# Window attention: softmax sums per pair of blocks over 128 columns, with the inverse spread by one product for either side

## The edit

The marks get a column layout by pair: one product now sums 128 columns (two neighbouring blocks) into 128 columns of `sums`, and there are four of them for a window in place of eight. Each sum is written twice, to two sets of 16 rows. The reciprocal and its two parts are taken over 128 columns in place of 64. The spread then makes two products for each part, one for the left and one for the right block of the pairs: 32 products over 64 columns in place of 16.

```diff
-        proj, marks = sb("proj", [P, P]), sb("sum_marks", [P, 2, SB, 2 * C])
-        spread, eye16 = sb("spread", [P, WPH, P], F16), sb("eye", [P, P], BF16)
+        proj, marks = sb("proj", [P, P]), sb("sum_marks", [P, 2, PAIRS, 2 * C])
+        spread, eye16 = sb("spread", [P, WPH, 2, P], F16), sb("eye", [P, P], BF16)
...
-        inv, inv_parts = sb("inv", [P, TOK]), sb("inv_parts", [P, 2, TOK], F16)
+        inv, inv_parts = sb("inv", [P, 2 * TOK]), sb("inv_parts", [P, 2, 2 * TOK], F16)
...
                 for j in range(WPH):
-                    for part in range(2):
-                        last = nc.tensor.matmul(misc[1][:, j * TOK:(j + 1) * TOK], spread[:, j, :], inv_parts[:, part, :],
-                                                start=(part == 0), stop=(part == 1))
+                    for side in range(2):
+                        for part in range(2):
+                            last = nc.tensor.matmul(misc[1][:, j * TOK:(j + 1) * TOK], spread[:, j, side, :],
+                                                    inv_parts[:, part, side * TOK:(side + 1) * TOK],
+                                                    start=(side == part == 0), stop=(side == part == 1))
...
-                for g in range(SB):
+                for p in range(PAIRS):
                     for t in range(4):
-                        last = nc.tensor.matmul(sums[2 * C * t:2 * C * (t + 1), 0:TOK], marks[:, second, g, :],
-                                                block_of(quad, t)[:, g * TOK:(g + 1) * TOK],
-                                                start=(second == 0 and g == 0), stop=(second == 1 and g == SB - 1))
+                        last = nc.tensor.matmul(sums[2 * C * t:2 * C * (t + 1), 0:P], marks[:, second, p, :],
+                                                block_of(quad, t)[:, p * P:(p + 1) * P],
+                                                start=(second == 0 and p == 0), stop=(second == 1 and p == PAIRS - 1))
...
-                nc.vector.reciprocal(inv[:, :], sums[:, 0:TOK]).then_inc(inv_whole, 1)
+                nc.vector.reciprocal(inv[:, :], sums[:, 0:P]).then_inc(inv_whole, 1)
...
-    for g in range(SB):
+    for p in range(PAIRS):
         for h in range(HEADS):
             for second in range(2):
-                at = second * SB * HEADS + g * HEADS + h
-                sum_marks[h * TOK:(h + 1) * TOK, second, g, at] = 1.0
+                at = (second * PAIRS + p) * HEADS + h
+                sum_marks[h * TOK:(h + 1) * TOK, second, p, [at, C + at]] = 1.0
                 for t in range(4):
-                    spread[2 * C * t + at, 4 * second + t, g * C + h * HD:g * C + (h + 1) * HD] = 1.0
+                    for side in range(2):
+                        c0 = (2 * p + side) * C + h * HD
+                        spread[2 * C * t + at, 4 * second + t, side, c0:c0 + HD] = 1.0
```

More of the change, by code:

```diff
@@ L1415 @@
     column = lambda v: np.tile(v.reshape(-1), P // v.size)
-    sum_marks = np.zeros((P, 2, SB, 2 * C), np.float32)
-    spread = np.zeros((P, WPH, P), np.float16)
-    for g in range(SB):
+    sum_marks = np.zeros((P, 2, PAIRS, 2 * C), np.float32)
+    spread = np.zeros((P, WPH, 2, P), np.float16)
+    for p in range(PAIRS):
         for h in range(HEADS):
             for second in range(2):
-                at = second * SB * HEADS + g * HEADS + h
-                sum_marks[h * TOK:(h + 1) * TOK, second, g, at] = 1.0
+                at = (second * PAIRS + p) * HEADS + h
+                sum_marks[h * TOK:(h + 1) * TOK, second, p, [at, C + at]] = 1.0
                 for t in range(4):
-                    spread[2 * C * t + at, 4 * second + t, g * C + h * HD:g * C + (h + 1) * HD] = 1.0
+                    for side in range(2):
+                        c0 = (2 * p + side) * C + h * HD
+                        spread[2 * C * t + at, 4 * second + t, side, c0:c0 + HD] = 1.0
     top_rows = np.zeros((P, 3 * HEADS), np.float32)
```

## The program it belongs to

```python
qkv = (win @ qkv_w.T + qkv_b).reshape(B_, N, 3, HEADS, hd).transpose(2, 0, 3, 1, 4)
q, k, v = (qkv[0] * hd ** (-0.5), qkv[1], qkv[2])
attn = softmax(einsum('bhnd,bhmd->bhnm', q, k), axis=-1)      # N = 64 tokens
out = einsum('bhnm,bhmd->bhnd', attn, v)
out = out.transpose(0, 2, 1, 3).reshape(B_, N, Cc) @ proj_w.T + proj_b
```

## Where the time went without the edit

| | before |
|---|---|
| median of 3 runs | 8471.33 us (8462.7 to 8475.82) |
| the profiled execution, its own time | 8498.01 us |
| its span in the trace | 8496.3 us |
| TensorE (PE) busy, whole span | 7542.2 us (89%), 134642 products |
| VectorE (DVE) busy, whole span | 4493.8 us (53%) |
| ScalarE (ACT) busy, whole span | 4439.8 us (52%) |
| products of `add_up` (L636) | 872.1 to 4510.7 us, 32768 records |
| PE busy from 1000 to 4500 us | 3089.01 us of 3500 |
| DVE and ACT busy there | 2326.64 and 1953.58 us |
| TensorE's granted clock there | 0.97 of full speed |

### One profiled run, no edit

How to read it: one execution, slowest core, us unless ns; L and a number is a source line. 1 busy time by engine, 2 the same in 40 slices (tenths; PEclk the granted TensorE clock), 3 DMA queues, 4 the chain that set the end, 5 groups by cost and what they waited for, 6 DMA issues and landing times. The chain is left out here.

```text
span 8496.3 us, 312301 instructions
## 1 busy us (share of the span) xinstructions
PE 7542.2 (89%) x134642; PEld 3836.1 (45%) x134642; DVE 4493.8 (53%) x5241; ACT 4439.8 (52%) x4967; POOL 1522.9 (18%) x2467
## 2 busy tenths in 40 slices
PE   5996888888888888888888999799989999888886
PEld 2442666666666666666663222233333333223232
DVE  2444766666666666666663333355545555344343
ACT  3553555555555555555555666444434444455554
POOL 1434111011111111111012444200000000122222
PEclk9997999999999999999999999999999999999998
DMA  9996444444444444444444666544444554466665
GB/s 262 275 283 171 143 134 132 132 134 133 135 134 132 131 132 132 135 133 132 130 133 120 156 156 155 136 154 155 157 144 144 156 155 157 139 178 182 173 178 155
DMA packets 1115583, 1318.45 MB, mean 155 GB/s; under 512 B 180176, under 2 KB 915152, under 8 KB 1098096
## 3 DMA queue, kind: packets, MB, share of 16 engines
q1 hardware_dynamic: 942064, 881.98, 37.4%
q0 software_dynamic: 135552, 402.80, 14.9%
q10 hardware_dynamic: 36864, 16.79, 0.9%
HBM read 688.88 MB, written 557.06 MB: 147 GB/s over the span
## 5 line engine op out<-in xcount | busy, mean ns | idle before, releaser
L708 ACT ACTIVATE at_probs<-at_ps_t 128x1024 f32<-128x1024 f32 x1024 | 1049.5, 1025 | 1405.0 <-PE at_ps_t L604 1403.5
L777 DVE TENSOR_REDUCE at_top<-at_ps_s 128x16 bf16<-128x1024 f32 x1024 | 1258.5, 1229 | 708.9 <-PE at_ps_s L588 697.3
L1044 PE MATMUL layer_ps<-layer_x_parts,layer_taps 128*128 128x512 f16 x4644 | 1179.6, 397 | 256.8 <-DVE layer_x_parts L1261 234.7
L1044 PE MATMUL layer_ps<-layer_h_parts,layer_taps 128*128 128x512 f16 x4644 | 1115.5, 381 | 12.4 <-DVE layer_y L1281 12.4
L1267 DVE TENSOR_TENSOR layer_h_parts<-layer_hidden,layer_h_parts 128x2048 f16<-128x2048 f32 (+1 forms) x195 | 443.8, 2276 | 950.4 <-ACT layer_h_parts L1232 950.4
L1220 ACT ACTIVATE layer_hidden<-layer_ps,layer_bias 128x2048 f32<-128x2048 f32 (+1 forms) x195 | 383.0, 1964 | 965.0 <-PE layer_ps L1044 965.0
L1044 PEld LDWEIGHTS layer_ps<-layer_x_parts,layer_taps 128*128 128x128 f16 x4644 | 425.1, 99 | 961.5 <-issue 342.6
L604 PE MATMUL at_ps_t<-at_qs,at_ks 98*64 98x128 f16 x16384 | 683.5, 226 | 102.6 <-issue 101.9
L1261 DVE TENSOR_TENSOR layer_x_parts<-layer_x,layer_x_parts 128x2176 f16<-128x2176 f32 (+1 forms) x195 | 468.5, 2402 | 578.4 <-ACT layer_x_parts L1212 578.3
L636 PE MATMUL at_ps_sums<-at_probs,at_sum_marks 128*32 128x64 f32 x32768 | 640.0, 223 | 116.0 <-issue 114.2
L935 ACT ACTIVATE mlp_hid<-mlp_ps,b 128x1024 f32<-128x1024 f32 x512 | 569.5, 1113 | 293.7 <-PE mlp_ps L907 293.3
(11 more groups left out here) (106 smaller groups left out, 9513.0 us busy)
## 6 DMA issues: line engine op xcount, KB each, us to landing
layer_x<-y SPq DMA_DIRECT2D x128, 1088.0 KB, 6.4
qk_scratch<-at_qk SPq DMA_DIRECT2D x256, 512.0 KB, 3.1
y<-layer_y POOLq DMA_DIRECT2D x248, 512.0 KB, 7.6
at_ks<-qk_scratch SPq DMA_DIRECT2D x3072, 32.0 KB
at_qs<-qk_scratch SPq DMA_DIRECT2D x1536, 64.0 KB
pos_x<-in_x SPq DMA_DIRECT2D x512, 128.0 KB, 9.1
y<-pos_y POOLq DMA_DIRECT2D x512, 128.0 KB, 6.9
at_x<-y SPq DMA_DIRECT2D x128, 512.0 KB, 4.6
```

Of the source, the lines that this page charges most:

```text
L708: nc.scalar.activation(probs[i % NPROBS][:, :, :], scores_t[:, :, :], ACT.Exp).then_inc(probs_ready, 1)
L777: nc.vector.tensor_reduce(top[half][:, :, w:w + 4].rearrange("q (h p) w -> q p w h", h=HEADS)[:, p:p + 2], scores[:, :, :].rearrange("q b ...
L1044: last = nc.tensor.matmul(out[:, t, :], taps[:, wpart, t // 2, shift, :], src[:, bank_slots(t, shift), part, 2:2 + QW], start=(shift == 0 ...
```

## Forecast, written ahead of the run

TensorE was taken to set the pace in the attention stage. Sums -25, spread +143, inverse +115 and issue gaps -125 us sum to +108 us, giving 8578 us, between 8490 and 8690 (slower 0.78).

## Measured

Run time went up by 1.3%.

| | before | after |
|---|---|---|
| median | 8471.22 us (8462.7 to 8475.82) | 8581.14 us (8580.0 to 8582.12) |
| ratio, with its 95% interval | | 1.0131 (1.0113 to 1.0148) |
| span of the profiled execution | 8496.3 us | 8578.9 us |
| instructions in it | 312301 | 287725 |

The account below looks back on a forecast made before the run.

Parts of the forecast that it names:

- TensorE sets the pace, so what lengthens its stream or makes it wait is paid in full: Attention stage: TensorE is busy 3089 of 3500 us, VectorE and ScalarE have slack; lengthening or waiting is paid 256 times.
- The sums are limited by columns, not by the number of products: Sums calls: the columns streamed stay the same, so only 0.05 us is saved on each of 512 calls, -25 us.
- The longer spread costs 143 us: Spread on TensorE: 32 products in place of 16, priced at 0.56 us more for each of 256 calls, +143 us.
- The inverse costs 115 us: Reciprocal and splits over 128 columns: +0.6 us, mostly exposed as TensorE's wait, 256 x 0.45 = +115 us.
- Fewer gaps, 125 us, with help from the new waits: TensorE's issue gaps: fewer products mean fewer gaps, and the new waits let issue time catch up, -125 us.
- The way to a faster kernel: Rival: sums limited by product count, or gaps nearly vanish; 0.2 us off each sums call, 300 us of gaps: 8330 us; faster 0.16.

## Review

### Why the prediction was right in its sum, and where its terms were off

**The main cause.** The change makes TensorE's own order longer in two places, and TensorE sets the pace of the attention. Sixteen more spread products a call cost 118 us of its busy time over 256 calls (162.3 to 280.7 us), and its wait for the inverse rose by 151 us (60.1 to 211.4). Against these 269 us stand about 190 us that the wider sums give back: 52 us of the sums' own busy time, 34 us of that of the weighing and the scores, and 106 us of issue gaps, idle time for which the profile names no wait (332.5 to 226.4). What is left, 77 us, is nearly all of the 82.6 us by which the profiled span grew; the medians differ by 110 us (8471 to 8581 us), as the profiled execution of the kernel before ran 27 us above its median. With one part alone, the longer spread took 1.8% more time than the kernel before, the longer inverse 1.1% more, and the wider sums 2.3% less.

**"TensorE sets the pace, so what lengthens its stream or makes it wait is paid in full": right by the medians.** With the 16 further products alone the kernel took 8594 us against 8434, 160 us more, where the products' busy time rose by 125. With the inverse over 128 columns alone it took 8531 us, 97 us more, where the wait rose by 106. The traces give less, 91 and 35 us; but the one of the kernel before is of an execution 64 us longer than the median beside these runs. With the spread moved behind the weighing in the changed kernel the wait fell from 211.4 to 1.8 us, and the time from 1.013 to 0.987 of the kernel before.

**"The sums are limited by columns, not by the number of products": right for an unbroken call.** Sixteen products of 128 columns (32 records) take 1.01 us, where 32 of 64 columns took 1.03. But this prices only calls that run without a break. From the start of a call to the start of the next group it took 1.41 us on average before and 1.12 us after, read off the timeline from 1000 to 4200 us, and the breaks are in the difference.

**"The longer spread costs 143 us": a little too much.** The 16 further products cost 0.46 us a call, not the 0.56 us of the first sixteen: 118 us.

**"The inverse costs 115 us": too little.** The chain grew by 0.50 us (the reciprocal from 555 to 953 ns, the two parts from 195 to 226 and 225 to 293), less than the 0.6 us estimated. But the wait grew by 0.59 us a call (151 us / 256), more than the chain. With the sums alone the wait rose from 60.1 to 90.8 us while the inverse stayed as it was, which fits gaps that had covered it and are gone. The step that failed is to price the exposed part from the kernel before, with its gaps in place.

**"Fewer gaps, 125 us, with help from the new waits": near in size, wrong in its reason.** The gaps fell by 106 us. With the sums alone, where the inverse stays short, they fell by more, from 332.5 to 129 us, and the kernel took 8231 us against 8434. The spans of these two traces lie 84 us further apart than the medians, so of the 203 us by which the gaps fell some 120 at least are due to the wider sums. So the smaller number of sums products takes them away without any help, and the other parts bring some back. Nor do the new waits hold gaps off in the changed kernel: with its spread moved behind the weighing the wait is gone, and the gaps are 190 us, not more than the 226 there were. With the longer spread alone there were 331 us of gaps. With the longer inverse alone there were 275, so that its wait may cover some there, but the difference to 332.5 is within the 64 us by which the trace of before is long.

**The way to a faster kernel was half right.** As its strongest rival the prediction had the gaps nearly vanish with the sums' products, and about 8330 us. Where the sums are changed alone, most of them go in the traces (332.5 to 129 us), and that kernel is 203 us faster, where the prediction had granted the sums and the gaps 150 us together. In the whole change the spread and the wait outweigh it.

**So that the sum came so close is in part luck.** The predicted 8578 us and the measured 8581 us agree closer than the terms do: the spread was priced 25 us too high, the inverse 36 us too low, and what the sums and the gaps give back some 40 us too low (150 against 192 us). The terms as measured give +77 us and not the +108 of the prediction; the rest of the measured 110 is mostly the 27 us by which the profiled execution of the kernel before lay above its median.

**What stays open.** With the three parts measured one at a time, their ratios multiply to 1.006, and together they gave 1.013. Either pair with the sums in it already shows the shortfall: sums and inverse 0.996 where the product is 0.988, sums and spread 1.0035 where it is 0.995. In the traces it stands as a longer wait in the first and as issue gaps in both. Gaps stand where TensorE's loop of six units turns over, at intervals of about 170 to 180 us: one of 2 to 3 us in most turns before, two in nearly every turn after, and one of about 4 us with the longer spread alone. The Trainium skill, page "Runtime: NRT & Kernel Launch", section "Instruction fetch mechanics", says that an engine's instructions are streamed in blocks of 16 KiB while it runs, and that a taken branch out of the part at hand stalls until the target has been fetched. The traces agree as far as they go: the queue named instruction moved 957 packets (15.68 MB, 16.4 KB each) before, 870 after and 810 with the sums alone, and the long gaps stand at the loop's turn.

The packets of that queue tie the other gaps to it as well. In the kernel before, the time of the sums products has 330 issue gaps of more than 0.3 us, 322 us together, and every one of them ends 1.2 to 1.9 us after a packet of the queue has landed, each behind a packet of its own; 824 packets land in that time. A moment picked at random stands that far behind a landing in 16% of cases. In the changed kernel all 164 such gaps end 1.1 to 1.9 us after a landing. So the issue gaps are read as TensorE waiting for its instructions; no run changed their supply by itself. What decides which packets come too late stays open: three kernels with the same 870 packets have 190, 226 and 247 us of gaps (the changed kernel with the spread moved, as it is, and with the inverse of before).

### What to carry to other kernels

Where a matrix engine sets the pace with streams of small products, count what a change does to the number of its instructions and to each wait in its order, apart from the columns: fewer products removed gaps that no product's own duration shows, and here these gaps end when a packet of instructions has landed. A helper result that the engine waits for (here a reciprocal) can get dearer when the engine's own work gets quicker (here the wait rose from 60.1 to 90.8 us with the reciprocal unchanged); look at once at whether its consumer can stand later in the order. And try the parts of such a change alone: here one of three gained 2.3%, and the two that it was bundled with cost more.

### What was not expected of the hardware

- Half as many sums products, with the same columns, took away issue gaps of TensorE: 332.5 to 129 us in the traces, some 120 us of it at least due to the products. They went ahead of groups that weren't changed as well: 78.1 to 1.4 us ahead of the scores.
- The issue gaps follow the instruction queue: in the kernel before, all 330 of more than 0.3 us among the sums products end 1.2 to 1.9 us after one of its packets has landed.
- A turn of TensorE's loop costs one or two gaps of 2 to 4 us, and how many differs with the instructions in the loop. The granted clock fell behind many of them: in the kernel before, it was 0.66 of full speed from 2000 to 2010 us, some 7 us of that at the lower of its two levels (1.2 GHz against 2.4), after a gap of 2.78 us that ended at 1999.2 us, and the weighing that followed took 1.94 us instead of 1.10.
- The reciprocal of 128 x 128 elements took 953 ns and that of 128 x 64 took 555 ns: 6.2 ns for each further column.
